# The gate of a gated linear attention: sigmoid by exp, ln and exp in the projecting rounds, multiplied by GpSimd, in place of one silu

**Profiler page.** How to read it: one execution, slowest core, us unless ns; L and a number is a source line. 1 busy time by engine, 2 the same in 40 slices (tenths; PEclk the granted TensorE clock), 3 DMA queues, 4 the chain that set the end, 5 groups by cost and what they waited for, 6 DMA issues and landing times. The chain is left out here.

```text
span 1056.6 us, 17608 instructions
## 1 busy us (share of the span) xinstructions
PE 933.2 (88%) x5414; PEld 581.2 (55%) x5432; DVE 698.0 (66%) x2510; ACT 550.1 (52%) x1066; POOL 381.8 (36%) x464
## 2 busy tenths in 40 slices
PE   6999699998999799989998998946986999994886
PEld 4756566655566467656756666532443565652442
DVE  4688433327887578864797423177886899964885
ACT  6722133334666866659322333235885555445893
POOL 3105768740000122322007788613211465531110
PEclk9999799998999999999899999976997999996998
DMA  9868988965442362114427888769900000000112
GB/s 321 320 226 294 180 193 211 215 130 191 135 158 75 140 230 105 74 49 144 180 66 154 170 239 199 112 217 233 204 0 1 1 1 0 0 1 1 42 40 80
DMA packets 77738, 140.74 MB, mean 133 GB/s; under 512 B 16433, under 2 KB 47521, under 8 KB 75553
## 3 DMA queue, kind: packets, MB, share of 16 engines
q1 hardware_dynamic: 60576, 111.28, 30.4%
q0 software_dynamic: 17088, 28.58, 17.3%
HBM read 82.17 MB, written 58.72 MB: 133 GB/s over the span
## 5 line engine op out<-in xcount | busy, mean ns | idle before, releaser
L740 POOL DMA_INDIRECT ffn_sums<-ffn0a_xT,ffn0a_into x40 | 62.5, 1562 | 19.9 <-issue 9.8
L740 POOL DMA_INDIRECT ffn_sums<-ffn0b_xT,ffn0b_into x40 | 62.7, 1567 | 14.2 <-issue 10.4
L2366 PE MATMUL main_ps_k<-dense_first_xb,main_w 128*128 128x512 bf16 x112 | 36.6, 398 | 19.4 <-ACT ffn1a_silu L2301 9.6
L2791 PE MATMUL main_ps_k<-mixing_first_xk,mixing_wk 128*128 128x512 f32 (+1 forms) x96 | 47.0, 613 | 4.2 <-POOL main_opened_mark L2008 4.2
L1196 DVE TENSOR_TENSOR ffn0a_h<-ffn0a_sg,ffn0a_ps_b 128x160 f32<-128x160 f32 x32 | 10.3, 321 | 54.0 <-ACT ffn0a_sg L1031 53.9
L1196 DVE TENSOR_TENSOR ffn0b_h<-ffn0b_sg,ffn0b_ps_b 128x160 f32<-128x160 f32 x32 | 10.3, 321 | 53.1 <-ACT ffn0b_sg L1031 53.0
L2796 PE MATMUL attn_ps_r<-mixing_first_xr,mixing_wr 128*128 128x512 f32 (+1 forms) x96 | 45.3, 594 | 0.0
L2806 PE MATMUL attn_ps_y<-mixing_wv,attn_out 128*128 128x256 f32 (+1 forms) x192 | 43.0, 379 | 1.2 <-ACT attn_yn L2748 1.2
L1822 DVE COPY_PREDICATED main_spare<-attn_attend_causal,attn_attend_ps_a 128x1024 f32<-128x1024 int32 x32 | 39.8, 1297 | 5.9 <-issue 5.9
L891 PE MATMUL ffn0b_ps_b<-main_x,ffn0b_h 128*32 128x256 f32 (+2 forms) x144 | 43.5, 403 | 0.0
L891 PE MATMUL ffn0a_ps_b<-main_x,ffn0a_h 128*32 128x256 f32 (+2 forms) x144 | 43.5, 403 | 0.0
(11 more groups left out here) (500 smaller groups left out, 2619.0 us busy)
## 6 DMA issues: line engine op xcount, KB each, us to landing
main_x<-w_experts SPq DMA_DIRECT2D x16, 1536.0 KB, 6.9
main_spare<-ffn_sums SPq DMA_DIRECT2D x20, 1024.0 KB, 5.5
ffn_sums<-main_lent SPq DMA_DIRECT2D x36, 512.0 KB, 6.0
ffn_sums<-main_x SPq DMA_DIRECT2D x28, 512.0 KB, 3.7
main_x<-ffn_sums POOLq DMA_DIRECT2D x12, 512.0 KB, 7.1
ffn_rows<-ffn0a_early SPq DMA_DIRECT2D x8, 512.0 KB, 9.3
main_spare<-ffn_sums SPq DMA_DIRECT2D x8, 512.0 KB, 4.6
ffn_rows<-ffn0b_early SPq DMA_DIRECT2D x8, 512.0 KB, 3.1
```

The source lines that it names most:

```text
L740: g.indirect_dma_start(out=sums[:, :], out_offset=IndirectOffsetOnAxis(ap=into[:, at, j:j + 1], axis=0), in_=ys[:, n % NY, :], in_offset=N ...
L2366: ins = mm(ps[:], wt[:, k, m * P:(m + 1) * P], xb[:, p, k, :], start=k == 0, stop=k == KD - 1)
L2791: ins = mm(ps_k[0:rows, m % 2], wk[:, k, at:at + rows], xk[:, p, k, :], start=k == 0, stop=k == KD - 1)
```

**Old kernel.**

| what | value |
|---|---|
| time, median of 3 (lowest, highest) | 1056.75 us (1055.28, 1057.07) |
| the profiled execution: its time, its span | 1058.43 us, 1056.6 us |
| busy: PE, DVE, ACT, POOL | 933.2 (88%), 698.0 (66%), 550.1 (52%), 381.8 (36%) us |
| mean granted TensorE clock | 0.953 |
| GpSimd's product of the state with the heads, 128x256 f32 | mean 727 ns, x15 |
| three rounds of `project`, from the first eviction of one (304.27) to that of the third after it (344.32) | 40.05 us, 13.35 each |
| gate evictions in `project`, 128x512 f32 | mean 687 ns, x16 |

**Computes.**

```python
q = x @ Wq
k = x @ Wk * scaling
gk = jax.nn.log_sigmoid(x @ Wkg1 @ Wkg2 + bkg2) / NORM_GK
v = x @ Wv
g = x @ Wg + bg
...
o = _chunked_gla(split(q, dk), split(k, dk), split(v, dv), split(gk, dk))
mu = o.mean(-1, keepdims=True)
var = o.var(-1, keepdims=True)
o = (o - mu) / jnp.sqrt(var + EPS)
o = o.transpose(0, 2, 3, 1, 4).reshape(b, T, D)
o = jax.nn.silu(g) * o
return o @ Wo
```

**Patch.** The sigmoid of a block is made as exp(-ln(1 + exp(-g))), three ScalarE instructions of 128x1024 into one buffer `sig`, and GpSimd multiplies it into `gT`. For blocks 0 to 6 this happens in `project`: exp at the end of a block's round, ln and the second exp among the evictions of the next round, GpSimd's multiply behind the next block's norm. ScalarE waits for that multiply before its last exponential of the round. `sig` lies in the last block's columns of qd and kn, so VectorE waits for the seventh multiply before it writes there. Block 7 is done in `attend`: three instructions ahead of the steps, the multiply in GpSimd's step 1. Both table loads are gone. The clearing of the second score buffer goes from VectorE to GpSimd, and `heads` into another buffer.

```diff
+def gate_exp(nc, gT, sig, sems, b):
+
+    exp_made, ln_made, sig_made, multiplied = sems
+    nc.scalar.activation(sig, gT[:, :, ds(b * BN, BN)], ACT.Exp, scale=-1.0).then_inc(exp_made, 1)
+
+
+def gate_ln(nc, sig, sems, b):
+
+    exp_made, ln_made, sig_made, multiplied = sems
+    nc.scalar.wait_ge(exp_made, b + 1)
+    nc.scalar.activation(sig, sig, ACT.Ln, bias=1.0).then_inc(ln_made, 1)
+
+
+def gate_sig(nc, sig, sems, b):
+
+    exp_made, ln_made, sig_made, multiplied = sems
+    nc.scalar.wait_ge(ln_made, b + 1)
+    nc.scalar.activation(sig, sig, ACT.Exp, scale=-1.0).then_inc(sig_made, 1)
+
+
+def multiply_gate(nc, gT, sig, sems, b):
+
+    exp_made, ln_made, sig_made, multiplied = sems
+    nc.gpsimd.wait_ge(sig_made, b + 1)
+    cols = ds(b * BN, BN)
+    nc.gpsimd.tensor_tensor(gT[:, :, cols], gT[:, :, cols], sig, ALU.mult).then_inc(multiplied, 1)
...
-                each(pool, ln.pool, NB, 1)
+                def work(j, following):
+                    b, p, i = j
+                    if following:
+                        ln.pool(following)
+                    if not isinstance(b, int) or b > 0:
+                        multiply_gate(nc, gT, sig, gate_sems, b - 1)
+
+                rounds(pool, lambda j: None, work, NB)
...
+                    if not following:
+                        dve.wait_ge(gate_multiplied, NB - 1)
...
                         ins.then_inc(v_kept, 1)
+                        if n == 1 and (not isinstance(b, int) or b > 0):
+                            gate_ln(nc, sig, gate_sems, b - 1)
...
                                      bias=bg[:, n:n + 1]).then_inc(g_kept, 1)
+                        if n == 0 and (not isinstance(b, int) or b > 0):
+                            gate_sig(nc, sig, gate_sems, b - 1)
...
                     ins.then_inc(rests_made, 1)
+                    act.wait_ge(g_kept, 2 * b + 2)
+                    after(act, gate_multiplied, b)
                     act.wait_ge(rests_made, b + 1)
                     s.activation(up_[:], cum[:], ACT.Exp, scale=1.0 / NORM_GK).then_inc(exps_made, 1)
+                    if following:
+                        gate_exp(nc, gT, sig, gate_sems, b)
...
-                s.preload_act_table_set(SILU)
                 keep_kd(NB - 1)
...
-        heads = sc.sb("heads", [P, 2 * PAIR])
+        sig = sc.sb("sig", [P, KD, BN])
+        heads = ew.lent[:, 2 * H1 + 2 * D:2 * H1 + 2 * D + 2 * PAIR]
...
+                    if isinstance(c, int) and c == 1:
+                        multiply_gate(nc, gT, sig[:], gate_sems, NB - 1)
...
+                g.memset(att[:, 1], 0.0).then_inc(att_cleared, 1)
...
-                        after(dve, gated, 1)
+                        dve.wait_ge(gate_multiplied, NB - 1 if isinstance(c, int) and c < 2 else NB)
...
-                vec.memset(att[:, 1], 0.0).then_inc(cleared, 1)
-                dve.wait_ge(cleared, 2)
+                dve.wait_ge(att_cleared, 1)
...
-                for n in range(0, T, 2048):
-                    ins = nc.scalar.activation(gT[:, :, n:n + 2048], gT[:, :, n:n + 2048], ACT.Silu)
-                ins.then_inc(gated, 1)
-                nc.scalar.preload_act_table_set(EXP_AND_LN)
+                gate_exp(nc, gT, sig[:], gate_sems, NB - 1)
+                gate_ln(nc, sig[:], gate_sems, NB - 1)
+                gate_sig(nc, sig[:], gate_sems, NB - 1)
...
-        qd = sc.sb("qd", [P, T])
-        kn = sc.sb("kn", [P, T])
+        qk = sc.sb("qk", [P, 2, T])
+        qd, kn = qk[:, 0, :], qk[:, 1, :]
+        sig = qk[:, :, (NB - 1) * BN:]
```

More of the change, by code:

```diff
@@ L1430, in load, with project @@
             start(self.bg, w["a0_bg"].rearrange("(k p) -> p k", p=P)).then_inc(self.landed, 16)
-def project(nc, name, x, con, gw, qd, kn, kd, v, gT, decay, combine, ln):
+def gate_exp(nc, gT, sig, sems, b):
[14 more added lines that the diff above has]
+    nc.gpsimd.tensor_tensor(gT[:, :, cols], gT[:, :, cols], sig, ALU.mult).then_inc(multiplied, 1)
+def project(nc, name, x, con, gw, qd, kn, kd, v, gT, sig, gate_sems, decay, combine, ln):
     with Scope(nc, name) as sc:
@@ L1483, in project @@
         ln.xT_users = [(qk_made, 1)]
+        gate_exp_made, gate_ln_made, gate_sig_made, gate_multiplied = gate_sems
         with nc.Block(no_gpsimd_drain=True) as block:
@@ L1710, with attend @@
 PAIR = 2 * DV
-def attend(nc, name, x, con, w, qd, kn, kd, v, gT, decay, spare, ew, ahead):
+def attend(nc, name, x, con, w, qd, kn, kd, v, gT, gate_sems, decay, spare, ew, ahead):
     with Scope(nc, name) as sc:
@@ L1741, in attend @@
         ew.place([kn[:, s * SEQ:s * SEQ + read * P] for s in range(2)])
[L1742 to L1745, removed]
+        names = ("att_cleared weights constants zeroed cleared staged copied a_made a_kept o_made s_made s_added s_masked "
+                 "centered squared var_made lnv_made rstd_made on_made y_gated w_made x_added")
+        (att_cleared, weights, constants_made, zeroed, cleared, staged, copied, a_made, a_kept, o_made, s_made, s_added, s_masked,
+         centered, squared, var_made, lnv_made, rstd_made, on_made, y_gated, w_made,
          x_added) = (sc.sem(n) for n in names.split())
@@ L1987, in attn0 @@
         gT = sc.sb("gT", [P, KD, T])
+        gate_sems = tuple(sc.sem(n) for n in ("gate_exp_made", "gate_ln_made", "gate_sig_made", "gate_multiplied"))
         decay = sc.sb("decay", [P, NT])
-        project(nc, name + "_project", x, con, gw, qd, kn, kd, v, gT, decay, combine, head)
-        attend(nc, name + "_attend", x, con, w, qd, kn, kd, v, gT, decay, spare, ew, ahead)
+        project(nc, name + "_project", x, con, gw, qd, kn, kd, v, gT, sig, gate_sems, decay, combine, head)
+        attend(nc, name + "_attend", x, con, w, qd, kn, kd, v, gT, gate_sems, decay, spare, ew, ahead)
 E1 = 8
```

**After the run.** New time over old: 1.0136, so slower.

The changed kernel took 1072.43 us (median of 4 runs, 1068.84 to 1075.62) against 1056.91 us before: 1.0136 times as long, 95% interval 1.0097 to 1.0175. The forecast was 1052.5 us.

The account below looks back on a forecast made before the run. TensorE was taken to bound the projecting rounds, ScalarE the recurrence's start. 5.7 us gained there, less 0.8 (last round) and 0.6 (other rounds), about 4.3 us, gave 1052.5 us, range 1049.8 to 1056.5.

Parts of the forecast that it names:

- the price of GpSimd's multiply: Projecting rounds: at most 2.9 us each, between GpSimd's other work, ended before ScalarE asks for the buffer; no term in the sum.
- The gain at the start of the recurrence: Without silu and table load ahead of the first eviction, the third step's first matmul comes at 373.3, not 379.02: 5.7 us gained.
- two steps at 5.97 us: Start of the recurrence: the first step takes as long as later ones, 5.97 us, so two such steps follow 361.37.
- What the three functions put on ScalarE cost: Projecting part: TensorE stays the bound, costing 0 to 1 us (0.6 in the sum) over seven rounds, plus 0.8 in the last.
- 0.8 us more in the last: Last projecting round: nothing hides two inserted functions; up_ about 1 us later, the product with rest about 0.8 us later.
- the forecast gain: Whole kernel: 5.7 less 0.8 less 0.6, about 4.3 us faster; chance of faster 0.72.
- The strongest way to a slower time: Seven rounds: multiply and VectorE disturb each other, or evictions reach TensorE late, 1 us each; about 1059 us; slower 0.09.

**Why the prediction was wrong.**

The step that failed is the price of GpSimd's multiply, which the forecast's sum put at nothing, since it "lies between its other work and ends before ScalarE asks for the buffer". I had costed the multiply as time of an idle engine (at most 2.9 us; it took 2.34 to 2.90) and asked only who waits for its result. It did end before ScalarE asked. But while it ran it held up VectorE: a product on 128x4 elements took up to 2.14 us in place of 0.17, a norm product up to 2.49 in place of 0.41, a running sum 3.27 in place of 1.22: seven multiplies, one hold of about 2.0 us in each, 14.0 us in all over the projecting part, which grew from 108.2 to 126.8 us. That is the main cause of the slower time. With the multiply cut to 4 of 512 columns and everything else of the change left in, that part took 109.7 us and the kernel 1054.29, 0.9953 times the kernel before (interval 0.9933 to 0.9974); with the multiply alone put on the kernel before it took 1073.95 us, 1.0138 times (1.0094 to 1.0183).

**How 14 us of held instructions became 18.6 us of a stage bound by TensorE.** The holds fell on VectorE's path to TensorE: a late `last` (the product on 128x4) delays ScalarE's exponentials and so VectorE's next round, whose norm products are held in turn. TensorE waited 12.0 us for the norm in four rounds and 3.0 us for the last round's product, 13.2 us more than before in all. After two of its three long waits for the norm, of 4.50 and 3.57 us, its granted clock fell (0.82 as the mean of the round from 341.05 to 359.85, 0.94 over the stage, 0.99 before); after the other, also of 3.57 us, it stayed up. So the matmuls themselves got longer: TensorE was busy for 5.2 us more, and 13.2 and 5.2 make 18.4 of the 18.6. The warming ahead of the recurrence took 2.2 us longer too.

**The gain at the start of the recurrence**, where silu had held up the first eviction, came, a little smaller than forecast: 5.7 us forecast, 4.8 measured (17.65 to 12.82 us from the first output matmul to the third step's). I had taken two steps at 5.97 us; the first takes 5.95 now, in place of 10.78, but the second still 6.87, as before. How much of it silu gave and how much the clearing of the score buffer, moved to GpSimd with it, no run takes apart.

**What the three functions put on ScalarE cost** was forecast at 1.4 us: TensorE stays the bound, at 0.6 us (0 to 1) over the rounds, and 0.8 us more in the last. With the multiply cut to 4 columns the projecting part took 1.5 us more than before (109.7 and 108.2 us). The total fits partly by luck: the last round took 0.4 us more and the seven before it 1.1, so that two misses of opposite sign cancelled. That kernel was 4.9 us faster between the medians (3.3 by these stages, 4.8 gained and 1.5 lost), where 4.3 were forecast; but it leaves nearly all of the multiply out. With the whole product, cut in eighths and with ScalarE's wait for the buffer moved behind the exponential that VectorE needs, the kernel took 1055.9 us, 0.9977 times the kernel before (0.995 to 1.0003). So no run shows the forecast gain with all of the work done.

**The strongest way to a slower time** in the forecast named this mechanism ("multiply and VectorE disturb each other"), but at 1 us a round and 1059 us in all. Each hold measured about 2.0 us, twice that, and with the waits and the clock behind them the seven cost 17.1 us of the projecting part in place of 7 (126.8 us less the 109.7 with 4 columns); I had also no row beside it, and gave all slower times 0.09. The timeline before had what was needed for a better price: VectorE busy for 81 of 108 us in that stretch, with four `tensor_scalar` for the norm (1.38 us) and several instructions with two SBUF inputs in every round, so that seven multiplies of up to 2.9 us could meet some of them for up to 20 us in all (an estimate, from the forecast's 2.9 us); 14.0 were measured. By the rule of the Trainium skill (SBUF — State Buffer, "Who interferes with whom") a `tensor_scalar` in a two-port mode, and an instruction with two SBUF inputs, contend with a GpSimd instruction that reads SBUF. The held ones were `tensor_scalar` and one running sum, which has both inputs in SBUF.

**What to carry to other kernels.**

Elementwise work given to an idle GpSimd was not free here, where VectorE ran products with scalars and instructions with two SBUF inputs: look at what VectorE does in the stretch in which the GpSimd instruction will run, and price one hold of nearly its full length for each (about 2.0 us for a multiply of 2.34), then ask who waits for VectorE. A long GpSimd instruction can be cut into pieces, but together they then take longer (eight of them 3.4 us undisturbed and up to 6.5 beside VectorE, in place of 2.34), so nothing on the path should wait for the last of them; with both minded the projecting part took 111.2 us in place of 126.8, and 108.2 before. And a gain at one place (4.8 us here) is to be weighed with the waits that its new work makes in a stage that TensorE bounds.

**What the runs showed of the hardware.**

How small the held instruction was did not matter: one on 4 elements a partition took 2.14 us in place of 0.17, one on 256 took 2.49 in place of 0.41. The hold goes both ways: a multiply of 2.34 us took 2.90 when it met a running sum under way, and in eighths it took 3.6 us in the last round and up to 6.5 in the first, where pieces of 0.45 us took up to 1.51. And TensorE's clock cost came on top of some of its waits, and the length of the wait alone did not tell which: behind one wait of 3.57 us, eight transposes took 1.97 us (1.04 without a wait) and eight matmuls 5.44 (3.60), at a granted clock of 0.62 from 350.88 to 358.00; behind another of 3.57 us they took 1.09 and 3.60, at 1.00. With the multiply alone on the kernel before, they took 1.97 and 4.33 us behind a wait of 2.48 us, and 1.09 and 3.60 behind one of 2.41.
